# Input scales made pair by pair inside attention, and the ternary transposes moved into the stage that uses them

**Profile.** The page is one execution under the profiler, slowest core; times in us unless marked ns, Lnnn a source line. Parts: engine busy times, 40 slices in busy tenths (PEclk is TensorE's granted clock), DMA queues, the critical chain, the costliest instruction groups (busy, mean ns, idle before and its releaser), DMA issues.

```text
span 682.9 us, 10639 instructions
## 1 busy us (share of the span) xinstructions
PE 589.4 (86%) x3636; PEld 462.6 (68%) x3636; DVE 418.5 (61%) x784; ACT 304.7 (45%) x496; POOL 154.6 (23%) x207
## 2 busy tenths in 40 slices
PE   3789999856666657848999999999999999999995
PEld 2567777642334336637888888888888888888884
DVE  4737776759999966863545545544555454545543
ACT  3556566534999845632322232232232333322232
POOL 3627753027777726100000000000000000000000
PEclk9989999976999978987999999999999999999999
DMA  9400000001000008733222113222122212241211
GB/s 247 177 1 1 2 2 2 2 2 62 1 0 1 0 1 267 216 91 99 66 70 65 61 63 124 61 70 70 63 92 92 61 62 67 65 126 63 61 61 46
DMA packets 37353, 45.91 MB, mean 67 GB/s; under 512 B 10640, under 2 KB 24608, under 8 KB 37184
## 3 DMA queue, kind: packets, MB, share of 16 engines
q1 hardware_dynamic: 34224, 41.19, 20.0%
q0 software_dynamic: 1008, 3.67, 1.6%
q10 hardware_dynamic: 2080, 0.52, 0.4%
HBM read 41.04 MB, written 4.33 MB: 66 GB/s over the span
## 4 chain that ended last, share of the span: by engine, by line
PE 53%; DVE 1%; ACT 0%; issue 0%; DVEq 0%
PE psG L1420 6%; PE psY L1433 6%; PE psU L1420 6%; PE psG L1422 6%; PE psG L1421 6%; PE psU L1422 6%; PE psU L1421 6%; PE psY L1436 6%; PE psY L1435 6%; PE psT L1446 1%; DVE act_lo L1517 0%; DVE x_tok L1515 0%; DVE x_tok L1511 0%; DVE x_tok L1524 0%; ACT act_hi L1482 0%; ACT x_tok L1488 0%
## 5 line engine op out<-in xcount | busy, mean ns | idle before, releaser
L1482 ACT ACTIVATE act_hi<-x_tok 128x512 fp32r<-128x512 f32 x88 | 55.6, 632 | 197.1 <-DVE x_tok L1515 197.1
L1511 DVE TENSOR_TENSOR x_tok<-psU,x_tok 128x512 f32<-128x512 f32 x88 | 60.9, 692 | 110.1 <-PE psU L1422 110.1
L1517 DVE TENSOR_TENSOR act_lo<-x_tok,act_hi 128x512 fp32r<-128x512 f32 x88 | 61.0, 693 | 63.8 <-ACT act_hi L1482 63.8
L1476 ACT ACTIVATE x_tok<-psG 128x512 f32<-128x512 f32 x88 | 52.8, 600 | 49.4 <-PE psG L1422 49.4
L1420 PE MATMUL psG<-h3T_hi,wg_lo 128*128 (+1 forms) x176 | 69.8, 397 | 2.2 <-PEq L1121 2.2
L1433 PE MATMUL psY<-act_hi,wd_lo 128*128 128x512 f32 x176 | 68.9, 392 | 1.7 <-DVE act_lo L1517 1.6
L1422 PE MATMUL psG<-h3T_hi,wg_hi 128*128 (+1 forms) x176 | 69.0, 392 | 0.0
L1420 PE MATMUL psU<-h3T_hi,wu_lo 128*128 (+1 forms) x176 | 69.0, 392 | 0.0
L1421 PE MATMUL psG<-h3T_lo,wg_hi 128*128 (+1 forms) x176 | 69.0, 392 | 0.0
L1422 PE MATMUL psU<-h3T_hi,wu_hi 128*128 (+1 forms) x176 | 68.9, 392 | 0.0
L1421 PE MATMUL psU<-h3T_lo,wu_hi 128*128 (+1 forms) x176 | 68.9, 392 | 0.0
(11 more groups left out here) (220 smaller groups left out, 1162.4 us busy)
## 6 DMA issues: line engine op xcount, KB each, us to landing
cw_rows<-cw_spill SPq DMA_DIRECT2D x80, 128.0 KB, 2.9
cw_rows<-cw_spill SPq DMA_DIRECT2D x16, 224.0 KB, 2.9
cw_rows<-cw_spill SPq DMA_DIRECT2D x16, 192.0 KB, 2.8
w_stage<-in_L_ffn_w_gate_dram SPq DMA_DIRECT2D x11, 256.0 KB, 3.7
w_stage<-in_L_ffn_w_up_dram SPq DMA_DIRECT2D x11, 256.0 KB, 3.1
cw_rows<-cw_spill SPq DMA_DIRECT2D x16, 160.0 KB, 2.6
wg_nat<-in_L_attn_w_gate_dram SPq DMA_DIRECT2D x1, 2048.0 KB, 8.7
x_spill<-x_tok SPq DMA_DIRECT2D x1, 2048.0 KB, 7.6
```

Source lines behind the costliest of these rows:

```text
L1476: nc.scalar.activation(a[s % 2][:, :], psG[s % 2][:, :], ACT.Silu).then_inc(s_silu, 1)
L1482: nc.scalar.activation(a_hi[s % 2][:, :], a[s % 2][:, :], ACT.Copy).then_inc(s_hi, 1)
L1511: nc.vector.tensor_tensor(a[s % 2][:, :], psU[s % 2][:, :], a[s % 2][:, :], ALU.mult).then_inc(s_t, 1)
L1517: nc.vector.tensor_tensor(a_lo[s % 2][:, :], a[s % 2][:, :], a_hi[s % 2][:, :].bitcast(F32), ALU.subtract).then_inc(s_lo, 1)
```

**Starting point.**

| | us |
|---|---|
| median of 3 runs (lowest, highest) | 685.62 (684.96, 687.32) |
| the profiled execution, its own time | 684.45 |
| its span, first to last instruction | 682.9 |
| mean granted TensorE clock, share of full speed | 0.95 |

**Computes.**

```python
x = x + xattn(layernorm(x), ctx, Wq, Wkv_expand, Wout)          # 16 heads of 16, causal, 64 tokens a sequence
x = x + attn(layernorm(x), w_gate, g_gate, w_down, g_down)      # the quantised layers
x = x + ffn(layernorm(x), gate_w, w_gate, w_up, w_down)         # 16 experts, top 6

def bitlinear(x, w, g):                    # x (tokens, in), w (out, in)
    xn = x * rsqrt(mean(x * x) + EPS) * g
    s = 127 / clip(max(abs(xn)), 1e-5);  xq = clip(round(xn * s), -128, 127) / s     # one scale a token
    t = 1 / clip(mean(abs(w)), 1e-5);    wq = clip(round(w * t), -1, 1) / t          # ternary weights
    return xq @ wq.T

y = bitlinear(x, w_gate, g_gate);  gate, v = split(y, 2)         # 256 -> 2 x 1024
return bitlinear(silu(gate) * v, w_down, g_down)                 # 1024 -> 256
```

**Patch.** The quantise stage is removed. Its parts, and most of the input scales of the bitlinear stage, go to other places:

- For pairs 0 to 5, mean and variance (`input_moments`), x minus mean times gain with the inverse root (`input_rows`, on POOL, seven instructions a pair) and the largest magnitudes (`input_tops`, on DVE) are made in the turns of attention. The six small scale instructions run on DVE at the end of turn 7 for tiles 0 to 7 and at the end of turn 9 for tiles 8 to 11. For tiles 12 to 15 all of it happens in the bitlinear stage.
- The ternary turns of POOL become 2, 5, 8 and 9; its loop gets two turns more.
- The transposes of the ternary weights come first in PE's stream of the bitlinear stage. The up part is laid into the four banks of `psUp`, the down part into `psH` and one new bank. Two of the four up copies go to DVE; the first up product waits for all four.
- The power, the scales and the statistics get buffers and semaphores that live from attention on.

```diff
+INPUT_PARTS = ((0, 8), (8, 12), (12, NT))
+EARLY_PAIRS = 6
+def input_moments(nc, k, dve, j):
+    need(dve, k.in_stats, 2 * j + 2)
+    for n in range(2 * j, 2 * j + 2):
+        nc.vector.bn_aggr(k.in_mv[:, n, :], k.xstats[:, n, :]).then_inc(k.in_mv_ready, 1)
+def input_rows(nc, k, pool, j):
+    cols = slice(2 * j, 2 * j + 2)
+    need(pool, k.in_mv_ready, 2 * j + 2)
+    nc.gpsimd.tensor_scalar(k.in_less[:, cols], k.in_mv[:, cols, 0], -1.0, 0.0, ALU.mult, ALU.add
+                            ).then_inc(k.in_less_ready, 1)
+    nc.gpsimd.tensor_scalar(k.in_tmp[:, cols], k.in_mv[:, cols, 1], 1.0 + EPS, EPS * EPS, ALU.mult, ALU.add
+                            ).then_inc(k.in_tmp_ready, 1)
+    pool.wait_ge(k.in_less_ready, j + 1)
+    for n in range(2 * j, 2 * j + 2):
+        nc.gpsimd.tensor_scalar(k.xg[:, n, :], k.x[:, n, :], k.in_less[:, n:n + 1], 1.0, ALU.add, ALU.mult
+                                ).then_inc(k.centred, 1)
+    pool.wait_ge(k.in_tmp_ready, j + 1)
+    nc.gpsimd.tensor_tensor(k.in_norm[:, cols], k.in_tmp[:, cols], k.minus_half[:, cols], ALU.pow
+                            ).then_inc(k.in_norm_ready, 1)
+    for n in range(2 * j, 2 * j + 2):
+        pool.wait_ge(k.centred, n + 1)
+        nc.gpsimd.tensor_tensor(k.xg[:, n, :], k.xg[:, n, :], k.g_in[:, :], ALU.mult).then_inc(k.xg_ready, 1)
+def input_tops(nc, k, dve, j):
+    cols = slice(2 * j, 2 * j + 2)
+    need(dve, k.xg_ready, 2 * j + 2)
+    nc.vector.tensor_reduce(k.top[:, 0, cols], k.xg[:, cols, :], AX.X, ALU.max, apply_absolute_value=True
+                            ).then_inc(k.top_ready, 1)
...
+    dve.wait_ge(k.top_ready, end // 2)
+    dve.wait_ge(k.in_norm_ready, end // 2)
+    in_turn(nc.vector.tensor_tensor(top, top, k.in_norm[:, cols], ALU.mult))
...
-        TERNARY_TURNS = (2, 3, 4, 5)
+        TERNARY_TURNS = (2, 5, 8, 9)
...
                         shifted(i - 1, 0)
+                    if 0 <= i - 3 < EARLY_PAIRS:
+                        input_moments(nc, k, dve, i - 3)
...
                         shifted(i - 1, 1)
+                    if 0 <= i - 4 < EARLY_PAIRS:
+                        input_tops(nc, k, dve, i - 4)
...
                         shifted(i - 1, 3)
...
+                    if i in (7, 9):
+                        input_scales(nc, k, dve, (i - 7) // 2)
...
-                for i in range(NP):
+                for i in range(NP + 2):
...
-                    keys(i)
+                    if i < NP:
+                        keys(i)
...
+                    if 0 <= i - 3 < EARLY_PAIRS:
+                        input_rows(nc, k, pool, i - 3)
                     if i in TERNARY_TURNS:
...
-def quantise_stage(nc, k):
...
+        psX = b.ps("psX", [P, IC, P], BF16)
+        psW = [psUp[:, n * 512:(n + 1) * 512].bitcast(BF16) for n in range(4)]
+        psWd = [psH, psX]
...
-                for n in range(3):
-                    quantise_input(n)
-                input_scales(nc, k, dve, 1)
+                quantise_input(0)
+                quantise_input(1)
+                up_weights(1)
+                up_weights(3)
+                quantise_input(2)
+                for j in (6, 7):
+                    input_moments(nc, k, dve, j)
+                for n in range(2):
+                    down_weights(n)
                 for n in range(NT + 3):
                     if n < NT:
                         hidden(n)
                     if 1 <= n <= NT:
                         hidden_scale(n - 1)
                     if n == 0:
+                        for j in (6, 7):
+                            input_tops(nc, k, dve, j)
                         input_scales(nc, k, dve, 2)
...
+                for j in (6, 7):
+                    input_rows(nc, k, pool, j)
...
-                for n in range(3):
-                    round_input(n)
-                for n in range(2):
-                    q_out(n)
+                round_input(0)
+                round_input(1)
+                up_weights(0)
+                up_weights(2)
+                q_out(0)
+                round_input(2)
+                q_out(1)
                 silu(0)
                 round_input(3)
...
+                for n in range(4):
+                    for c in range(4):
+                        for ic in range(DC):
+                            last = nc.tensor.transpose(psW[n][:, ic * 512 + c * P:ic * 512 + (c + 1) * P],
...
                 q_transposed(0)
                 q_transposed(1)
+                for n in range(2):
+                    for c in range(4):
+                        for dc in range(DC):
+                            last = nc.tensor.transpose(psWd[n][:, 2 * c + dc, :],
...
+                pe.wait_ge(s_wTact, 2)
+                pe.wait_ge(s_wTsb, 2)
                 up(0, 0)
                 up(0, 1)
```

More of the change, by code:

```diff
@@ new lines, in input_tops, with input_scales, in_turn @@
+def input_tops(nc, k, dve, j):
[3 more added lines that the diff above has]
+                            ).then_inc(k.top_ready, 1)
+def input_scales(nc, k, dve, part):
+    first, end = INPUT_PARTS[part]
+    cols = slice(first, end)
+    top, clipped, inverse = (k.top[:, n, cols] for n in range(3))
+    step = [6 * part]
+    def in_turn(ins):
+        ins.then_inc(k.scale_step, 1)
+        step[0] += 1
+        dve.wait_ge(k.scale_step, step[0])
+    dve.wait_ge(k.top_ready, end // 2)
+    dve.wait_ge(k.in_norm_ready, end // 2)
+    in_turn(nc.vector.tensor_tensor(top, top, k.in_norm[:, cols], ALU.mult))
+    in_turn(nc.vector.tensor_scalar(clipped, top, 1e-5, None, ALU.max))
+    in_turn(nc.vector.tensor_scalar(k.dq[:, cols], clipped, k.wmean[:, 0:1], 1.0 / 127.0, ALU.mult, ALU.mult))
+    in_turn(nc.vector.reciprocal(inverse, clipped))
+    in_turn(nc.vector.tensor_tensor(k.rscale[:, cols], inverse, k.in_norm[:, cols], ALU.mult))
+    in_turn(nc.vector.tensor_scalar(k.rscale[:, cols], k.rscale[:, cols], 127.0, None, ALU.mult))
@@ L329, in residual @@
                     for n in range(2 * j, 2 * j + 2):
-                        nc.vector.bn_stats(k.xstats[:, n, :], k.x[:, n, :])
+                        nc.vector.bn_stats(k.xstats[:, n, :], k.x[:, n, :]).then_inc(k.in_stats, 1)
                 def weight_means():
@@ L666, in _ @@
                         pe.wait_ge(s_wmean, 2)
[L669 to L699, removed]
@@ L783, in bitlinear_stage @@
         rounder = b.sb("rounder", [P, 1])
-        less = b.sb("less_mean", [P, NT - INPUT_PARTS[-1][0]])
         hqT = b.sb("hqT", [P, 2, IC, P], BF16)
@@ L789, in bitlinear_stage @@
         psD = b.ps("psD", [P, D])
-        (s_round, s_less, s_centred, s_xr, s_q, s_qT, s_qTsb, s_gate, s_v, s_silu, s_hid, s_ssq, s_hg) = (
-            b.sem("b_" + n) for n in ("round", "less", "centred", "xr", "q", "qT", "qTsb", "gate", "v", "silu", "hid",
+        (s_round, s_wT, s_wTsb, s_wTact, s_xr, s_q, s_qT, s_qTsb, s_gate, s_v, s_silu, s_hid, s_ssq, s_hg) = (
+            b.sem("b_" + n) for n in ("round", "wT", "wTsb", "wTact", "xr", "q", "qT", "qTsb", "gate", "v", "silu", "hid",
                                       "ssq", "hg"))
@@ L795, in bitlinear_stage @@
                                       "hqTsb", "down", "x2", "rows"))
-        SCALES = [7 * (p + 1) for p, (first, end) in enumerate(INPUT_PARTS) for n in range(first, end)]
+        psX = b.ps("psX", [P, IC, P], BF16)
+        psW = [psUp[:, n * 512:(n + 1) * 512].bitcast(BF16) for n in range(4)]
+        psWd = [psH, psX]
+        SCALES = [6 * (p + 1) for p, (first, end) in enumerate(INPUT_PARTS) for n in range(first, end)]
         with nc.Block() as block:
@@ L968, in hq_out, with up_weights @@
                     nc.scalar.activation(hqT[:, n % 2, :, :], psH[:, :, :], ACT.Copy).then_inc(s_hqTsb, 1)
-                for n in range(3):
-                    round_input(n)
-                for n in range(2):
-                    q_out(n)
+                def up_weights(n):
+                    act.wait_ge(s_wT, n + 1)
+                    nc.scalar.activation(k.wgT[:, :, n * 512:(n + 1) * 512],
+                                         psW[n].rearrange("p (c o) -> p c o", c=DC), ACT.Copy).then_inc(s_wTact, 1)
+                round_input(0)
[5 more added lines that the diff above has]
+                q_out(1)
                 silu(0)
@@ L1012, in h_transposed @@
                     need(pe, s_hqTsb, n)
+                    if n == 0:
+                        pe.wait_ge(s_wTsb, 4)
                     for c in range(IC):
@@ L1023, in down @@
                     last.then_inc(s_down, 1)
+                for n in range(4):
+                    for c in range(4):
+                        for ic in range(DC):
+                            last = nc.tensor.transpose(psW[n][:, ic * 512 + c * P:ic * 512 + (c + 1) * P],
+                                                       k.wgq[:, 4 * n + c, ic * P:(ic + 1) * P], k.identb[:, :])
+                    last.then_inc(s_wT, 1)
                 q_transposed(0)
                 q_transposed(1)
```

(20 more changed lines are left out.)

20 lines of the change are left out of this document (10 added, 10 removed).

**Predicted.** It took the stretch from attention's last turns to bitlinear's first tiles as a chain of latencies with no engine full; 5.9 won less 1.7 lost gives 4.2, from 685.62 to 681.4 us, range 679.4 to 684.8.

**Outcome.** The edit saved 0.68% of the run time.

| | before | changed |
|---|---|---|
| median of 8 runs (lowest, highest), us | 685.64 (684.37, 687.32) | 681.36 (678.05, 684.22) |
| the profiled execution, us | 684.45 | 684.22 |

The ratio is 0.9932, with a 95% interval of 0.9907 to 0.9958: the changed kernel is faster by 2.9 to 6.4 us; the forecast was a gain of 4.2. The profiled execution of the changed kernel is the longest of its eight. It serves to read the mechanism, not the size.

The account below looks back on a forecast made before the run.

Parts of the forecast that it names:

- The turns: Attention turns of 13.5 us: the added DVE and POOL work is hidden, cost 0 (at most 0.93 a turn).
- The ports rival: POOL's new instructions block DVE's in turns 3 to 8, each turn 1.2 to 1.6 longer, kernel 689; chance 0.10.
- The delay of 1.7: End of turn 7: six small DVE instructions ahead of residual(5), partly held by POOL, make E late by 1.7 us.
- The clock rival: PE's wait in turn 8 grows from 0.61 to 2.3 and the clock falls; gain 2.2, kernel 683.4; chance 0.18.
- Its price of 2: Turn 8 after a clock fall: 4 to 6 us at half speed, PE's part perhaps half, so 2 us.
- E: The end of DVE's work in attention, 144.40 before the change; forecast late at 146.1.
- The start of bitlinear, 5.9: From E to the second hidden tile: 17.7 us instead of 23.58, so 5.9 earlier.
- The rival of late pairs: POOL's pairs 6 and 7 slower or later in bitlinear, hidden(1) at E + 20 or later; kernel 684.6; chance 0.11.
- The last link named: Start of bitlinear: POOL's two late pairs, ending at E + 13.85, decide when hidden(1) starts.
- The same spacing behind `hidden(1)`: From hidden(1) on the loop has the same instructions, so hidden tiles 1 to 15 keep their spacing.
- The sum: Whole kernel: 5.9 earlier in bitlinear less 1.7 of the late E gives a gain of 4.2 us.

Follow-up runs that it names:

- e1: The changed kernel run again with nothing edited; median 682.60 us, ratio 0.9929 to the kernel before.
- e4: The changed kernel with the four aggregates of pairs 6 and 7 moved ahead of DVE's first subtraction in bitlinear; median 679.08 us, ratio 0.9898.
- e5: The changed kernel with only the early scales: weight transposes and copies in their own block ahead of bitlinear; median 684.21 us, ratio 0.9984.
- e7: The changed kernel with all twelve early scales in turn 9, late aggregates first, last scales ahead of hidden(0); median 674.19 us, ratio 0.9821.
- e2: The changed kernel with the scales of all twelve early tiles in turn 9, none in turn 7; median 678.87 us, ratio 0.9893.
- e8: The kernel before, unedited, in one run on the same chip as the run with both losses mended; 684.42 us.
- e6: The kernel before with only the weight transposes and copies moved into bitlinear, scales left in place; median 687.12 us, ratio 1.0013.
- e3: The changed kernel with 16 idle transposes put into PE's wait of turn 8, DVE's order unchanged; median 679.97 us, ratio 0.9912.

**Why the prediction was right, point by point.**

**The turns.** They stayed at 13.53 to 13.55 (residuals at 54.28, 67.81, 81.34, 94.88 and 108.42), and DVE's wait in the middle of a turn shrank from 1.92 to 1.74. The ports rival is out: turn 7 alone grew, by its six instructions.

**The delay of 1.7.** It measured 1.46 to 1.49 in the five traces that have it. The instruction beside the power took 0.15 and ended at 121.58, inside the power's 121.08 to 121.79. The forecast's own row for this, at 167.37, could not tell: it ended at 167.54, just as that power did (167.52). The third was held to the end of the first product (122.5), the fifth to that of the second (123.2), as forecast for the fifth; the residual was forecast at 123.25 and started at 123.44, in an execution that was 0.4 late by pair 4. The Trainium skill, "SBUF — State Buffer", section "Who interferes with whom", would hold the first of the six, which has two SBUF inputs, until the power ends; the trace disagrees for the power and agrees for the products, as before the change.

**The clock rival, 0.18.** This was the step that failed in the argument, though not in the sum. "A wait of 2.3 behind full work is a weaker cause than these several waits in a row" is wrong: the wait was 1.95, and the fall is there in all four traced executions that have the small instructions in turn 7 and PE idle (changed, e1, e4, e5), and in none of the others. Its price of 2 was right: turn 8 grew by 1.39 to 2.72. With the fall, E came at 149.20 and not at the 146.1 that the prediction named as its sign. How many of the untraced executions have the fall was not seen.

**The start of bitlinear, 5.9.** It was 7.0. The order of events is as forecast, each a little earlier: POOL's late pairs begin at E + 5.8 (6.15), its last product ends at E + 12.9 (13.9), since a pair takes 3.53 and not 3.85; `hidden(0)` E + 9.7 (10.9); `hidden(1)` E + 16.54 (17.7). Its seven instructions add up to nearly what was forecast; the gaps of 0.3 a pair that stood in the 3.85 are 0.1. The rival of late pairs (`hidden(1)` at E + 20 or later) is out. The last link named, POOL's late pairs and then its gain of tile 0, is confirmed by e4 and e7.

**The same spacing behind `hidden(1)`.** Wrong by 0.7, and the prediction had named this among the signs that it is wrong: 72.09 against 71.38, in e1, e2 and e5 too. The rows are `hidden(4)` and `hidden(15)` of the kernel before, then PE's wait and `hidden(4)` of the changed one:

```profile
182.22 1.27 DVE L822 SCALAR_TENSOR_TENSOR hid<-psUp,dq_all,gate 128x1024 f32<-128x1024 f32 x1
...
239.36 1.27 DVE L822 SCALAR_TENSOR_TENSOR hid<-psUp,dq_all,gate 128x1024 f32<-128x1024 f32 x1
```

```profile
165.88 0.39 PE L993 MATMUL psQ<-identb,q_in 128*128 128x128 bf16 x2 [4.55 <-DVE q_in L796]
```

```profile
180.66 1.27 DVE L805 SCALAR_TENSOR_TENSOR hid<-psUp,dq_all,gate 128x1024 f32<-128x1024 f32 x1
```

PE idles for 4.55 until `quantise_input(3)`, the clock is at 0.50 until 174.8, 9.1 us behind `hidden(1)` (before: until 171.2, 3.2 behind it), and the three steps from `hidden(1)` to `hidden(4)` take 14.92 instead of 14.24. Over the ten traces these steps go with the time for which the lower level lasts behind `hidden(1)`: 14.09 in e7, where it has been left by then; 14.23 to 14.24 for 3.2 to 7.7 us (before, e8, e6, e4); 14.92 to 14.93 for 8.2 to 9.1 us (e2, e5, e1, changed); 15.68 for 12.8 us (e3, whose whole spacing is 72.84). So the clock fits as the cause, but no run changes it there and nothing else.

**The sum.** 7.0 - 1.5 - 0.7 = 4.8 without a fall of the clock, 2.1 to 3.5 with one; measured 2.9 to 6.4. The forecast of 4.2 is right as a number because a term that was too small (5.9) and two losses that the sum left out offset each other, which is luck. With a fall the terms lie at or below the low end of what was measured; what makes up the rest was not found. In the profiled execution `hidden(15)` is only 1.5 earlier than before; 0.9 of this goes on the way to the route stage (see e8), and that stage took 53.42 against 51.77, at a mean clock of 0.76 against 0.87. Half of the difference is found in the kernel before, which in e8 took 52.64 there at 0.80. The other half is open: e1, the changed kernel again, took 53.71 at 0.75, and the six edited kernels took 52.3 to 52.6.

**What to carry to other kernels.**

In the traces six instructions of 0.2 us cost 3 to 4 us because they stood ahead of the one chain that PE waits for; the same six in a turn where DVE idles cost nothing, so a place in the queue is chosen by who waits behind it. Where a delay makes PE idle behind full work, count the granted clock of what follows, not the wait alone. A block between two stages goes only as a whole: here half of its content moved, either half, was worth nothing that could be measured.

**What the hardware showed that was not expected.**

- A wait of PE of 1.95 us in a stretch at full clock was followed by 3.4 us (e1) or 6.8 us (changed) at the lower level; waits of 0.60 and 0.61 in the same place left the clock at 1.00. The loss was about 0.4 of the time at the lower level (1.39 of 3.4, 2.63 of 6.8).
- Of DVE's small instructions beside a long POOL product, some were held to its end and some not. In the changed kernel a product of 128x4 and a scaling of 128x8 were held (1.56 for 0.16, 0.67 for 0.23), but a reciprocal of 128x8 beside POOL's next product was not (0.20 at 122.56); one of 128x1, at 168.18, took 0.21 inside the gain of tile 1 (167.09 to 169.44), and the reduce of 128x512 at 162.12 took its 0.69 inside the gain of tile 0.
